# A four-stage kernel on one core: resident layer tail, batched layer-norm inversion, 32 pieces per score row, pipelined deformable stage

## What was changed

1. **Heads:** `CHUNKS` goes from 28 to 32, so a piece has 98 columns, the candidate list 104 values in place of 92, and the others 160 in place of 140. `check` is parted: `collect` (copy and maximum of the flags) stays at piece 14, the reading of the register and the branch go to piece 24, and with them the release of `S`.
2. **Deformable stage:** the hardware loop becomes one written-out block. DVE's preparation of row block c+1 (reduction, masks, nine products and nine sums) is strewn between the gathers of row block c, one every fourth; the offset matmuls of row block c+2 go between PE's units from unit 44 on; taps are held twice; outputs of two pairs share a PSUM bank, opened by a matmul of zeros of 512 columns; two small DVE operations of the hats go to ACT.
3. **Layer tail:** the four pairs stay in SBUF (`X`) from `attention_out` to the second `layer_norm`, and each function is one block over all 28 chunks or 100 tiles. `attention_out` inverts the denominators before they are broadcast (392 columns for each pair), stores them to DRAM and loads them broadcast.
4. **Layer norm:** the variances of four chunks are put into one bank at 32 partitions each, and one reciprocal serves the four; a matmul with two rows spreads the result over the channels. The gain is applied by ACT.
5. **Feed-forward:** two tiles with two halves each are interleaved as four lanes, and the relu is in ACT's copy.
6. **Setup:** 8 more small DMAs for the selection matrix.

The diff, cut to what the steps need:

```diff
-CHUNKS = 28
+CHUNKS = 32
@@ attend, vector
-                if k % 8 == 0:
-                    dve.wait_ge(a_ev, AP * tile + k // 8 + 1)
+                if k == 0 or piece_of(k) > piece_of(k - 1):
+                    dve.wait_ge(a_ev, AP * tile + piece_of(k) + 1)
...
                         if k == 14 and before >= 0 and before % NT == 0:
+                            collect(before // NT, g)
+                        if k == 24 and before >= 0 and before % NT == 0:
                             check(before // NT, g)
                             checked = True
@@ deformable, tensor (new)
+                def out(u):
+                    c, i = divmod(u, NU)
+                    j = UNITS[i][2]
+                    pe.wait_ge(gathered, u + 1)
+                    if c >= 1 and i < PAIRS:
+                        pe.wait_ge(added, PAIRS * (c - 1) + 2 * (i // 2) + 2)
+                    if i < PAIRS and j % 2 == 0:
+                        pe.matmul(m.bank[6 + j // 2][:, :], m.wout, none[:, :], start=True, stop=False)
...
+                for u in range(NU * NCH):
+                    c, i = divmod(u, NU)
+                    taps(u)
+                    if u >= 2:
+                        out(u - 2)
+                    if c + 2 < NCH and i >= 44 and i % 2 == 0 and (i - 44) // 2 < R:
+                        offsets(c + 2, (i - 44) // 2)
@@ layer_norm (new)
+def resident(nc, ctx, m, name):
+    return ctx.enter_context(nc.sbuf_tensor(m.fresh(name), [128, PAIRS, TOK], F32))
...
+                for k in range(ALL + LAG):
+                    if k < ALL:
+                        centre(k)
+                    if 2 <= k < ALL + 2:
+                        variance(k - 2)
+                    if k >= LAG:
+                        back(k - LAG)
@@ attention_out, sync (new)
+                for j in range(PAIRS):
+                    sp.wait_ge(inverted, j + 1)
+                    sp.dma_start(m.rec[j].rearrange("h (p n) -> h p n", p=HD), den[:, j, :]).then_inc(stored, 16)
+                    sp.wait_ge(stored, 16 * (j + 1))
+                    if j >= 2:
+                        sp.wait_ge(divided, NC * (j - 1))
+                    sp.dma_start(over[:, j % 2, :], m.rec[j].rearrange("h (a n) -> h a n", a=1)
+                                 .to_broadcast([2 * NH, HD, TOK])).then_inc(over_in[j % 2], 16)
@@ program, layers
-            attention_out(nc, m)
-            layer_norm(nc, m, m.y, m.q, gain=ga[l], shift=ba[l])
-            top_feed_forward(nc, m)
-            layer_norm(nc, m, m.y, m.q, gain=gf[l], shift=bf[l])
+            with ExitStack() as tail:
+                X = resident(nc, tail, m, "tail")
+                attention_out(nc, m, X)
+                layer_norm(nc, m, X, gain=ga[l], shift=ba[l])
+                top_feed_forward(nc, m, X)
+                layer_norm(nc, m, X, dst=m.q, gain=gf[l], shift=bf[l])
```

More of the change, by code:

```diff
@@ L106, in check_of, with piece_of @@
     return next(k for k, tiles in enumerate(CHECKS) if t in tiles)
+def piece_of(k):
+    end = CHUNK * (k + 1)
+    return next(c for c in range(AP) if CW * sum(PIECES[:c + 1]) >= end)
 def attend(nc, m, base, n):
@@ L824, in deformable @@
         dx, dy, mask = d[:, 0:2 * KP:2, :], d[:, 1:2 * KP:2, :], d[:, 2 * KP:3 * KP, :]
+        R = 3 * KP
+        UNITS = [(ty, tx, j) for ty in range(5) for tx in range(5) for j in range(PAIRS)]
+        NU = len(UNITS)
+        HATS, MASKED, SUMS = 8, 3, 9
         with semaphores(nc, "loaded", "zeroed") as (loaded, zeroed), nc.Block() as block:
@@ L913, in _, with reach, reached @@
+                keep(0)
+                for c in range(NCH):
+                    hat(c)
+                    if c + 1 < NCH:
+                        keep(c + 1)
+            @block.vector
+            def _(dve):
+                def reach(c):
+                    dve.wait_ge(kept, R * (c + 1))
+                    if c >= 1:
+                        dve.wait_ge(far_s, 2 * c)
                     dve.tensor_reduce(far[:, 1:2], d[:, 0:2 * KP, :], AX.XY, ALU.max, apply_absolute_value=True)\
                        .then_inc(far_s, 1)
-                    dve.wait_ge(far_s, 1)
+                def reached(c):
+                    dve.wait_ge(far_s, 2 * c + 1)
@@ L949, in _, with prepare @@
                                                  ALU.add, ALU.add).then_inc(added, 1)
+                def prepare(c, i):
+                    if i == 4:
+                        reach(c)
+                    elif i == 8:
+                        reached(c)
+                    elif i in (12, 16, 20):
+                        weigh(c, (i - 12) // 4)
+                    elif 24 <= i <= 92 and i % 4 == 0:
+                        k, half = divmod((i - 24) // 4, 2)
+                        if half == 0:
+                            multiply(c, k)
+                        else:
+                            add(c, k)
@@ L952, in far_offsets @@
+                for i in range(NU):
+                    prepare(0, i)
+                for u in range(NU * NCH):
+                    c, i = divmod(u, NU)
+                    gather(u)
+                    if i == 1 and c >= 1:
+                        finish(c - 1)
+                    if c + 1 < NCH:
+                        prepare(c + 1, i)
+                finish(NCH - 1)
 def far_offsets(nc, m, x_in, out_b):
@@ L1891, in program @@
             m[name] = m.wmat[:, i, :]
-        with semaphores(nc, "loaded", "set") as (loaded, set_), nc.Block() as block:
+        with semaphores(nc, "loaded", "set", "zeroed", "rows") as (loaded, set_, zeroed, rows), nc.Block() as block:
             @block.sync
@@ L1925, in program @@
             far_offsets(nc, m, x, out_b)
-        layer_norm(nc, m, m.t, m.q)
+        with ExitStack() as first:
+            layer_norm(nc, m, resident(nc, first, m, "first"), src=m.t, dst=m.q)
         with nc.Fori(0, m.get("layers", 2)) as l:
```

757 lines of the change are left out of this document (445 added, 312 removed).

## The computation

```python
x = x + deformable_conv(group_norm(x))            # 16 groups x 9 taps, bilinear, offsets from a projection
t = tokens(x)                                     # (8, 3136, 64)
q = layer_norm(t)
for l in range(2):
    s = (q @ wq.T) (q @ wk.T).T / sqrt(8)         # per image and head: 64 heads, 3136 x 3136 scores
    a = softmax over the 32 largest of each row, weighted sum of v, then @ wo.T
    q = layer_norm(q + a) * ga + ba
    f = relu(the 32 largest of q @ wi.T) @ wf.T
    q = layer_norm(q + f) * gf + bf
t = t + q
t = t + mixture_of_experts(layer_norm(t))         # 8 experts, 2 chosen for each token
```

## Where the time went without the edit

| | us |
|---|---|
| median of 3 runs | 34383.22 (34372.67 to 34388.19) |
| profiled execution, its own time | 34385.38 |
| its span, first to last instruction | 34383.6 |
| PE / DVE / ACT / POOL busy | 25397.7 / 28198.8 / 23715.3 / 19622.5 |
| mean granted TensorE clock | 0.860 of 2.4 GHz |

### One profiled run, no edit

One profiled execution on the slowest core, in us unless ns is written; L12 is line 12 of the kernel. 1 busy time (PEld: TensorE's weight loads), 2 busy tenths in 40 slices (PEclk: granted clock), 3 DMA queues, 4 the chain that ended last, 5 costly groups with the idle time before them and its releaser, 6 DMA issues. The chain is left out here.

```text
span 34383.6 us, 612887 instructions
## 1 busy us (share of the span) xinstructions
PE 25397.7 (74%) x190752; PEld 11744.1 (34%) x190753; DVE 28198.8 (82%) x143340; ACT 23715.3 (69%) x28857; POOL 19622.5 (57%) x7792
## 2 busy tenths in 40 slices
PE   4656788685888877888635868888887688878537
PEld 4543333232333333333212333333333333333212
DVE  5557888888888888889676888888889888888675
ACT  1116788685888877888615868888888688878413
POOL 0005677574777766776504767777776577767300
PEclk7778899897999988999857989999999899989758
DMA  1001000000000000000101000000000000000111
GB/s 41 8 20 46 5 5 5 4 5 4 5 6 5 6 4 5 5 5 5 36 38 48 5 5 5 5 5 6 6 6 5 4 5 6 5 5 5 42 43 48
DMA packets 133716, 454.52 MB, mean 13 GB/s; under 512 B 29308, under 2 KB 85508, under 8 KB 112328
## 3 DMA queue, kind: packets, MB, share of 16 engines
q1 hardware_dynamic: 129832, 410.72, 3.6%
HBM read 244.71 MB, written 165.93 MB: 12 GB/s over the span
## 5 line engine op out<-in xcount | busy, mean ns | idle before, releaser
L226 POOL TENSOR_SCALAR Z<-S,M 128x3136 uint8<-128x3136 f32 (+1 forms) x2240 | 18386.7, 8213 | 7613.9 <-PE banks L330 6017.8
L504 DVE MAX8 C<-S 128x8 f32<-128x112 f32 x89600 | 18872.1, 266 | 2738.3 <-ACT S L415 1825.2
L415 ACT COPY S<-banks 128x896 f32<-128x896 f32 (+1 forms) x12800 | 10264.8, 820 | 3137.3 <-DVE C L504 1430.7
L445 ACT ACTIVATE W<-banks 128x1024 f32<-128x1024 f32 (+1 forms) x9524 | 9797.0, 1029 | 1747.3 <-PE banks L330 1684.5
L321 PE MATMUL banks<-Q,K 99*128 99x512 bf16 (+2 forms) x22550 | 6454.3, 371 | 3108.0 <-ACT S L415 1818.1
L283 PE MATMUL banks<-K,Q 96*128 96x448 bf16 x22400 | 6580.1, 372 | 2263.5 <-ACT S L415 1347.8
L366 PE MATMUL banks<-W,V 128*32 128x512 f32 (+1 forms) x45100 | 6849.0, 587 | 108.9 <-ACT W L448 78.9
L330 PE MATMUL banks<-NEG,Z 128*128 128x128 bf16 (+1 forms) x56300 | 6026.4, 224 | 0.0
L330 PEld LDWEIGHTS banks<-NEG,Z 128*128 128x128 fp8e4 x56300 | 4599.4, 101 | 1764.1 <-issue 261.5
L330 PE MATMUL banks<-NEG,ZA 128*128 128x128 bf16 (+1 forms) x24150 | 4784.6, 223 | 0.0
L321 PEld LDWEIGHTS banks<-Q,K 99*128 99x128 bf16 (+1 forms) x22550 | 1655.8, 100 | 7911.6 <-ACT S L415 4011.6
(11 more groups left out here) (206 smaller groups left out, 18917.5 us busy)
## 6 DMA issues: line engine op xcount, KB each, us to landing
q<-ln_o SPq DMA_DIRECT2D x20, 1568.0 KB, 5.1
ln_x<-y SPq DMA_DIRECT2D x16, 1568.0 KB, 6.0
K<-k_parts SPq DMA_DIRECT2D x130, 147.0 KB
Q<-q_parts SPq DMA_DIRECT2D x130, 147.0 KB
q_parts<-pj_parts SPq DMA_DIRECT2D x24, 784.0 KB, 4.7
k_parts<-pj_parts SPq DMA_DIRECT2D x24, 784.0 KB, 7.8
V<-v_rows SPq DMA_DIRECT2D x130, 112.5 KB, 7.4
v_rows<-pj_vt SPq DMA_DIRECT2D x8, 1800.0 KB, 12.0
```

Of the source, the lines that this page charges most:

```text
L226: pool.tensor_scalar(mask_at(tile)[0:rows, :].bitcast(U8), m.S[0:rows, slot(tile), :], m.M8[0:rows, side(i), t, 31:32], None, ALU.is_lt).t ...
L415: act.copy(m.S[0:rows, slot(tile), at:at + CW * w].rearrange("p (a n) -> p a n", a=w), m.AB[0:rows, pair(score_at[a]):pair(score_at[a]) + ...
L445: ins = act.activation(m.W[:, e % 4, 0:n_banks, :], m.AB[:, b:b + n_banks, :], ACT.Exp)
L504: ins = dve.max(m.C[0:rows, tile % 2, TOP_AT + k:RANKED:CHUNKS], m.S[0:rows, slot(tile), CHUNK * k:CHUNK * k + CHUNK])
```

## Measured

New time over old: 0.9023, so faster.

The changed kernel takes 31023.67 us (median of 4 runs, 30993.54 to 31038.62) against 34377.94 us before, a ratio of 0.9023 (95% interval 0.9008 to 0.9039). Predicted were 31083 us, in a range of 30700 to 31900. The profiled execution has a span of 31027.1 us, 3356.5 less than before, where the sum of the prediction had 3300.

A forecast was written before the change was run, and what follows sets the result against it. In the heads, 28.0 of 34.4 ms, PE and ACT were taken to set the pace, DVE following. Terms summed to -3300 us, from the profiled 34385 to 31085, less 2 to the median: 31083 us, range 30700 to 31900.

The forecast's parts named there:

- What bounds the heads: Heads: PE and ACT, taking turns through three pairs of banks, set the pace; DVE follows and nobody waits for it.
- rival that DVE becomes the pace: Heads: DVE's longer tiles are felt in full, +1184 us, giving 32270 us; chance 15%.
- signs of being wrong: ACT or PE waits for DVE outside searches, row blocks take over 130 us, or `attention_out` takes over 130.
- Fewer searches: Heads: 32 pieces mark 46 tiles for search instead of 99; 53 fewer at 27 us each, -1431 us.
- Longer tiles: Heads: a DVE tile grows from 6.70 to 7.07 us, hidden behind PE and ACT, 0 us; uncovered +1184.
- The later check: Heads: the remaining 46 searches start about 2 us later in the tile, 2.4 us each, +110 us.
- Deformable stage: Deformable stage: overlapping DVE's preparation with the gathers makes a row block 112 us instead of 157, stage 1616 us, -582.
- group of four: Deformable stage: four units take 4.25 us: long operation 2.26, one gather 0.39, wait about 1.2, gather 0.39.
- second rival: Deformable stage and layer norms: TensorE's clock stays low; 32260 us in full, some 31600 for half; chance 12%, mostly partial.
- attention_out and layer norms: Layer tails: `attention_out` -131 us in each layer; layer norms -147 and -141 in a layer, first -115, last -127.
- Feed-forward: Feed-forward: four lanes fill the waits, a round takes 0.69 us instead of 0.91; -161 us in each layer.
- fourth rival: Heads: 98-column piece maxima cost as much as 112 or more; slower than before from 0.207 us each; chance 1%.

The follow-up runs named there:

- extra3: The changed kernel with three more maxima of 98 columns for each tile on DVE, results unused: 31221.6 us.
- extra6: The changed kernel with six more maxima of 98 columns for each tile on DVE, results unused: 32146.7 us.
- nosearch: The changed kernel with the branch to the searches never taken, flags still summed, read and compared: 29716.0 us.
- ff2lanes: The changed kernel with the feed-forward's same instructions run tile by tile, two lanes instead of four: 31037.5 us.
- c32_k14: The changed kernel (32 pieces) with the register read and the release of S at piece 14 as before: 30966.1 us.

## Looking back

### Why the prediction was right, point by point

The stages and the mechanisms came as forecast. That the sum is within 57 us of 3357 is partly luck: single terms missed by 50 to over 100 us in both directions, and two came right from wrong parts.

- **What bounds the heads.** Right. PE and ACT set the pace, and little of DVE's addition was felt: 12 us more for a head cost 1.5 (extra3), and only with 25 us more did DVE become the pace (extra6). The rival that DVE becomes the pace is refuted; it would have needed 16 us more in a head (11 in an even one), and the change brought 9 by the tiles, less some 5 by the later read. My reading that nobody in the window waits for DVE was wrong for POOL, which waits for it 11.0 us in four waits. And by the letter one of my signs of being wrong came: ACT waits for DVE outside searches, 2.1 us in 800, which is too little to change the account.
- **Fewer searches.** The counts 99 and 46 are in the traces. The price is 28.4 us for the searches that stayed (nosearch) where I took 27. What the 53 that went were worth is not measured alone: at 28.4 they make 1505 us, at the 26.9 of the line in the prediction 1426.
- **Longer tiles.** The tile went to 7.05 to 7.07 us, as worked out. I put the cost at 0. Pieces and searches together brought 1343 or 1309 us in place of 1431, so between them the two terms were 88 to 122 us too good. If the searches were worth 1505, the longer tile costs 162 to 196 us, about a seventh of the 1184 that it adds to DVE's work, much like the 12% of extra3; if they were worth less, it costs less. The quiet heads show 40 us at most.
- **The later check.** I had +110. The times say 24 with 28 pieces and 58 with 32, the quiet heads 50 to 130 us, so its size is not settled; by the times I had 52 to 86 too much, which hides most of the miss above. My bounds for a check on DVE with the later read, 0.5 to 1.6 us, held at the lower end: it takes 0.4 to 0.5, and the read alone 0 to 0.2.
- **Deformable stage.** -582 predicted, -630 measured. The step that was mis-sized is the group of four: I let DVE gather once behind the long operation and then wait 1.2 us, 4.25 us in all. It gathers three times, since three units stand ready, waits 0.52, and the group takes 3.97 us. But from unit 44 on, with two groups of offsets in it, it takes 4.45, which I had spread over all units. In a row block of the trace 8 distances between long operations are 3.97 and 12 are 4.45 us, 4.26 in the mean, so the 108 us of my working came out by luck; measured are 108.8. The 112 that I took had 4 us for a falling clock, and the clock did not fall: 13 x 3.2 = 42 of the 48 us.
- **Clock.** The second rival did not come: 0.97 in the deformable stage, 0.84 to 0.94 in the layer norms. It is 0.50 in the feed-forward, where PE is busy 123 of 299 us and DVE 296, so nothing hangs on it. The price of this rival was also off by its own row block: 160 + 13 x 173 = 2409 us, not 2480.
- **attention_out and layer norms.** Within 5 us of each term. The 323.7 us of the earlier trace rows are more than the loads: they are for both layers, and the first wait of each, 80 and 77 us, reaches back into the heads. In the stage itself DVE waits about 106 us in a layer; the forecast did not use the 323.7. In the layer norms the right sum came from wrong parts. I had three matmuls of 0.75 us for a chunk, 2.3, and added gaps; the timeline shows 0.95 us from one to the next and 2.76 us for a chunk, for 28 chunks 77 of the 84 us:

```profile
15667.52 1.01 PE L1350 MATMUL banks<-ln_r,c_sel 2*128 2x448 f32 x2
...
15668.47 1.02 PE L1335 MATMUL banks<-tail,c_mean 128*128 128x448 f32 x2
...
15669.42 0.94 PE L1342 MATMUL banks<-ln_q,c_mean 128*32 128x448 f32 x2
...
15670.28 1.01 PE L1350 MATMUL banks<-ln_r,c_sel 2*128 2x448 f32 x2
```

- **Feed-forward.** -161 predicted, -189 measured, in each layer. The round takes 0.64 us where I had 0.69. That is 20 of the 28 us. The reason that I gave, four lanes, was wrong (ff2lanes); the tails are 596 and 574 us long, the second a little below the 590 to 640 that I gave.
- **Piece maxima.** The fourth rival had them at 0.207 us or more; they start 0.16 us apart.

So of the 56 us by which the sum missed, the deformable stage gave 48 and the feed-forward 56, and the heads took 51 back. The small miss of the heads is itself a difference of two larger ones.

### What to carry to other kernels

A share of 93% says little on what an engine's next microsecond costs; who waits for whom does, and adding known work in two steps measures the room to a few us. Where a step depends on an earlier one of the same engine, wait for that one and not for everything issued: here, by the rows, this gave what interleaving was meant to give. In a loop between two engines look at how many units the one may run ahead while the other is in its longest operation; one unit more was worth 112 us here.

### What the runs showed of the hardware

Reading a register just behind the operations that write its source leaves DVE idle for 0.86 to 1.41 us (c32_k14, 1.15 in the mean), and ten maxima later it costs 0 to 0.2 us (changed kernel). The program's time did not gain from it: DVE had room, and the kernels with the later read are 24 us (28 pieces) and 58 us (32) slower. Four kernels with the same instructions in the heads differ there by up to 80 us (0.3%) in one profiled execution each, and by 35 us in their medians; the runs of one kernel differ by 8 to 45 us. A difference of that size between two kernels need not come from their code.
